# Three feed-forward blocks of a graph network, taken by halves of the tokens instead of whole

## The diff under test

Norm, turn, scaling, up, GELU, down and end statistics are done for tiles 0 and 1, then for tiles 2 and 3. A step of the feed-forward now has two hidden chunks of one half: the up products are twice as many with 256 columns each, the GELU is two pairs of 256 columns for one of 512, the down products are as many and as wide as before. The turn of a half goes to one bank, `P1`. The second half is turned two steps into the feed-forward of the first. The statistics and the first dot products of the first half's end stand in the second half's steps. GpSimd takes each norm in two calls of two tiles. `WARM` is empty, the whole `ORDER` is another one, and the load of the first weights signals another semaphore.

```diff
-WARM = {("rank", 1, 1): 6, ("rank", 1, 2): 3, ("row", 0): 2, ("row", 1): 8, ("row", 13): 2, ("row", 15): 2,
...
-        ("weigh", 0, 4, 3): 2, ("weigh", 1, 4, 0): 1}
+WARM = {}
...
+            def turn_half(s, u, half):
+
+                free.wait("P1")
+                keep_warm(PB[1], "turn", s, u, half)
+                if half:
+                    pe.wait_ge(y_rest[s], rest_before(s, u + 1))
+                else:
+                    pe.wait_ge(y_ready[s], y_before(s, u + 1))
+                for c in range(ND):
+                    for t in tiles_of(half):
+                        at = c * D + t % 2 * P
+                        last = nc.tensor.transpose(PB[1][:, at:at + P], Y[:, t, c * P:c * P + P], ident[:, :])
+                last.then_inc(yT_ready[s], 1)
+                free.by("P1", (lo_ready[s], h_before(u) + 2 * half + 2))
...
+                        for i in range(2):
+                            c = p % 4 * 2 + i
+                            for k in range(ND):
+                                w = slice(k * HID + c * P, k * HID + c * P + P)
+                                last = mm3(U[p % 2][:, i * D:i * D + D], WH[:, W_UP + l, w], WL[:, W_UP + l, w],
+                                           *hT(s, k, half * D, D), i == 0 and k == 0, k == ND - 1)
...
-                        for dst in (GH[:, c % RING, :], G32[:, c % 2, :]):
-                            nc.scalar.activation(dst, U[c % 2][:, :], ACT.Gelu,
-                                                 bias=b1_col[:, l, c:c + 1]).then_inc(g_ready[s], 1)
-                            yield
...
+                        for i in range(2):
+                            c = p % 4 * 2 + i
+                            for dst in (GH[:, p % RING, i * D:i * D + D], G32[:, p % 2, i * D:i * D + D]):
+                                nc.scalar.activation(dst, U[p % 2][:, i * D:i * D + D], ACT.Gelu,
+                                                     bias=b1_col[:, l, c:c + 1]).then_inc(g_ready[s], 1)
+                            yield
...
+                        if p == 6:
+                            end_statistics(0)
+                        if p == 7:
+                            end_scaled(0)
+                        if p == 8:
+                            end_rows(0)
+                        yield
+                    end_statistics(1)
+                    yield
+                    end_scaled(1)
+                    end_rows(1)
                     yield
```

More of the change, by code:

```diff
@@ L394, in turn_banks @@
         def turn_banks(s, u):
-            return (PB, "P") if s and u == 0 else (GB, "G") if not s and u == 2 else (U, "U")
+            return (PB, "P") if s and u == 0 else (U, "U")
         def front_bank(s, n):
@@ L418, in dots_of, with halved, tiles_of, var_before @@
         def dots_of(use):
-            return DOTS + (DOTS + 1) * use
+            return DOTS + (DOTS + 2) * (use - 1)
+        def halved(u):
+            return 2 <= u < 8
+        def tiles_of(half):
+            return range(2 * half, 2 * half + 2)
+        def var_before(u):
+            return sum(4 if halved(n) else 2 for n in range(u))
+        def rstd_before(u):
+            return sum(2 if halved(n) else 1 for n in range(u))
+        def shift_before(u):
+            return sum(2 if halved(n) else 1 for n in TURN_OF if n < u)
+        def h_before(u):
+            return sum(4 if halved(n) else 2 for n in TURN_OF if n < u)
+        def y_before(s, u):
+            return sum(NT if n not in TURN_OF else 3 if (s, n) == (0, 0) else 2 for n in range(u))
+        def rest_before(s, u):
+            return sum(1 if (s, n) == (0, 0) else 2 for n in TURN_OF if n < u)
         def idle(n):
@@ L527, in project_v @@
                     yield
-            return warm, keep_warm, mm3, turn, h_ready, hT, to_T, to_N, project_qk, project_v
+            return warm, keep_warm, mm3, turn, turn_half, h_ready, hT, to_T, to_N, project_qk, project_v
         def scalar_parts(act, free):
@@ L534, in rectified @@
                 v = TURN_OF[u]
-                free.wait(f"hT{s}")
+                for half in range(2):
+                    free.wait(f"hT{s}{half}")
                 for c in range(ND):
@@ L591, in moments, with half_moments @@
                 v.tensor_scalar(mean_neg[:, s, :], mv[:, s, :, 0], -1.0, None, ALU.mult).then_inc(var_ready[s], 1)
+            def half_moments(s, u, half, src):
+                n = 2 * NT * u + NT * half
+                c = slice(2 * half, 2 * half + 2)
+                for t in tiles_of(half):
+                    v.bn_stats(stats[:, s, t, :], src(t)).then_inc(stat_done[s], 1)
+                for t in tiles_of(half):
+                    dve.wait_ge(stat_done[s], n + t % 2 + 1)
+                    v.bn_aggr(mv[:, s, t, :], stats[:, s, t, :]).then_inc(stat_done[s], 1)
+                dve.wait_ge(stat_done[s], n + NT)
+                v.tensor_scalar(ve[:, s, c], mv[:, s, c, 1], EPS, None, ALU.add).then_inc(var_ready[s], 1)
+                v.tensor_scalar(mean_neg[:, s, c], mv[:, s, c, 0], -1.0, None, ALU.mult).then_inc(var_ready[s], 1)
             def norm(s, u, src, dst=Y):
-                dve.wait_ge(rstd_ready[s], u + 1)
+                dve.wait_ge(rstd_ready[s], rstd_before(u) + 1)
                 if dst is Y:
@@ L616, in project_qk @@
                     .then_inc(qk_lo[s], 1)
-            return masks, copy_mask, statistics, moments, norm, rectified, project_qk
+            return masks, copy_mask, statistics, moments, half_moments, norm, rectified, project_qk
         def bcast(src):
@@ L888, in later @@
                         yield from rank1(s, l)
-                        yield from idle(len(tail_steps))
-                        norm(s, 2 + 2 * l, XN[s])
-                        yield
-                        yield from idle(1 + len(turn_steps))
-                        yield from idle(len(forward_steps))
-                        norm(s, 3 + 2 * l)
+                        yield from idle(9)
+                        norm(s, 2 + 2 * l, XN[s], 0)
+                        yield from idle(4)
+                        norm(s, 2 + 2 * l, XN[s], 1)
+                        yield from idle(len(halved_tail_steps) + len(entry_steps) - 13)
+                        yield from idle(9 + 15)
+                        norm(s, 3 + 2 * l, None, 0)
+                        yield from idle(len(forward_steps) - 24)
+                        norm(s, 3 + 2 * l, None, 1)
                     norm(s, 8, X[s])
@@ L1222, in tail, with entry @@
                         yield
+                def entry(s, u):
+                    turn_half(s, u, 0)
+                    yield from idle(len(entry_steps))
                 def forward(s, l):
[L1225 to L1235, removed]
-                        last.then_inc(up_ps[s], 1)
-                        free.by(f"U{c % 2}", (g_ready[s], 2 * (NC * l + c + 1)))
@@ L1239, in seed, with up @@
[L1239 to L1245, removed]
+                    def up(p):
+                        half = p // 4
+                        free.wait(f"U{p % 2}")
+                        if p in (0, 1, 4):
+                            keep_warm(U[p % 2], "up", s, l, p)
+                        if p % 4 == 0:
+                            n = h_before(2 + 2 * l) + 2 * half + 2
+                            pe.wait_ge(lo_ready[s], n)
+                            pe.wait_ge(hi_ready[s], n)
+                        for i in range(2):
[4 more added lines that the diff above has]
+                                           *hT(s, k, half * D, D), i == 0 and k == 0, k == ND - 1)
+                        last.then_inc(up_ps[s], 1)
+                        free.by(f"U{p % 2}", (g_ready[s], 4 * (NC * l + p + 1)))
@@ L1246, in seed @@
+                    def seed(half):
+                        free.wait(f"Y{half}")
+                        pe.wait_ge(t_ready[s], 4 * l + 2 * half + 2)
+                        for t in tiles_of(half):
                             for k in range(ND):
                                 last = nc.tensor.matmul(
-                                    YB[t // 2][:, (t % 2) * D + k * P:(t % 2) * D + k * P + P], tT[:, k, t * P:t * P + P],
+                                    YB[half][:, (t % 2) * D + k * P:(t % 2) * D + k * P + P], tT[:, k, t * P:t * P + P],
@@ L1251, in seed, with down @@
                         last.then_inc(seed_ps[s], 1)
[L1253 to L1258, removed]
+                    def down(p, i):
+                        half, c = p // 4, p % 4 * 2 + i
+                        if c == 0:
+                            seed(half)
+                        pe.wait_ge(glo_ready[s], NC * l + p + 1)
+                        pe.wait_ge(g_ready[s], 4 * (NC * l + p + 1))
@@ L1259, in down @@
                         w = slice(c * D, c * D + D)
-                        for t in range(2 * half, 2 * half + 2):
-                            g = slice(t * P, t * P + P)
```

(112 more changed lines are left out.)

228 lines of the change are left out of this document (100 added, 128 removed).

## The computation

```python
x = node_features
for l in range(3):
    si = x @ attn_w[l, :d]
    sj = x @ attn_w[l, d:]
    scores = si[:, :, None] + sj[:, None, :] + attn_b[l]
    scores = jnp.where(scores >= 0, scores, 0.2 * scores)
    attn = jax.nn.softmax(jnp.where(mask, scores, -jnp.inf), axis=-1)
    agg = jnp.einsum('bij,bjd->bid', attn, x)
    h = layernorm(x + agg, g1[l], beta1[l])
    ff = jax.nn.gelu(h @ W1[l] + b1[l], approximate=False) @ W2[l] + b2[l]
    x = layernorm(h + ff, g2[l], beta2[l])
```

## Where the time went without the edit

| what | before |
|---|---|
| time, median of 3 runs | 434.19 us (433.81 to 434.54) |
| time of the profiled execution | 433.8 us |
| span of its slowest core | 432.1 us |
| spans of its 8 cores | 425.5 to 432.1 us |
| TensorE busy | 401.1 us, 93% |
| VectorE busy | 307.0 us, 71% |
| ScalarE busy | 255.7 us, 59% |
| GpSimd busy | 115.1 us, 27% |
| granted TensorE clock, mean of the slowest core | 0.966 |

### One profiled run, no edit

How to read it: one execution, slowest core, us unless ns; L and a number is a source line. 1 busy time by engine, 2 the same in 40 slices (tenths; PEclk the granted TensorE clock), 3 DMA queues, 4 the chain that set the end, 5 groups by cost and what they waited for, 6 DMA issues and landing times. The chain is left out here.

```text
span 432.1 us, 7937 instructions; the slowest of 8 cores (425.5 to 432.1 us)
## 1 busy us (share of the span) xinstructions
PE 401.1 (93%) x2797; PEld 251.5 (58%) x2797; DVE 307.0 (71%) x910; ACT 255.7 (59%) x459; POOL 115.1 (27%) x148
## 2 busy tenths in 40 slices
PE   6999999999999689999899999999999998999785
PEld 6344343345337356756576766757666674767674
DVE  4796658532846964796997678699738559979777
ACT  3244445655586389546767554857655546675785
POOL 5550101330413316731322423024310300221000
PEclk9995999899999779999999999999999999999898
DMA  8673374265823203421000200000000000000002
GB/s 222 163 191 74 99 190 118 33 170 101 149 87 49 49 1 99 49 58 42 2 1 2 80 18 2 0 2 1 3 2 0 2 2 1 2 0 2 2 0 99
DMA packets 22808, 23.38 MB, mean 54 GB/s; under 512 B 7136, under 2 KB 18544, under 8 KB 22512
## 3 DMA queue, kind: packets, MB, share of 16 engines
q1 hardware_dynamic: 18432, 19.57, 16.3%
q0 software_dynamic: 4208, 3.28, 5.8%
q10 hardware_dynamic: 128, 0.02, 0.0%
HBM read 22.96 MB, written 3.15 MB: 60 GB/s over the span
## 5 line engine op out<-in xcount | busy, mean ns | idle before, releaser
L1910 DVE TENSOR_TENSOR arena<-g_full,arena 128x512 f16<-128x512 f32 x48 | 34.1, 717 | 47.1 <-ACT g_full L1560 33.2
L1560 ACT ACTIVATE arena<-U,b_col 128x512 f16<-128x512 f32 x48 | 33.0, 687 | 37.3 <-PE U L459 33.5
L1392 ACT ACTIVATE arena<-U 128x512 f32<-128x512 f32 x64 | 36.2, 598 | 30.0 <-PE U L946 29.9
L457 PE MATMUL Y<-weights_hi,arena 128*128 128x256 f16 x192 | 52.3, 273 | 0.5 <-DVE arena L1910 0.5
L438 POOL TENSOR_TENSOR rstd<-ve,minus_half 128x4 f32<-128x4 f32 x20 | 22.2, 1112 | 114.9 <-DVE mean_neg L591 114.8
L459 PE MATMUL Y<-weights_hi,arena 128*128 128x256 f16 x192 | 52.3, 273 | 0.0
L458 PE MATMUL Y<-weights_lo,arena 128*128 128x256 f16 x192 | 52.3, 273 | 0.0
L457 PE MATMUL U<-hT_hi,weights_hi 128*128 128x512 f16 x112 | 43.7, 390 | 3.5 <-DVE hT_lo L1650 2.2
L457 PE MATMUL G<-arena 128*128 128x256 f16 x160 | 43.7, 273 | 2.5 <-DVE arena L1955 1.5
L458 PE MATMUL G<-arena 128*128 128x256 f16 x160 | 43.6, 273 | 0.0
L459 PE MATMUL G<-arena 128*128 128x256 f16 x160 | 43.6, 273 | 0.0
(11 more groups left out here) (292 smaller groups left out, 977.3 us busy)
## 6 DMA issues: line engine op xcount, KB each, us to landing
arena<-in_L_gnn_W SPq DMA_DIRECT2D x5, 1024.0 KB, 5.5
weights_hi<-in_L_gnn_W POOLq DMA_DIRECT2D x6, 512.0 KB, 6.6
qk_parts<-arena SPq DMA_DIRECT2D x8, 256.0 KB, 3.0
arena<-qk_parts SPq DMA_DIRECT2D x12, 128.0 KB, 4.0
z<-in_adj SPq DMA_DIRECT2D x1, 1024.0 KB, 9.3
probs<-in_adj SPq DMA_DIRECT2D x1, 1024.0 KB, 8.5
mask_self<-in_L_gnn_W SPq DMA_DIRECT2D x1, 1024.0 KB, 5.4
out<-x SPq DMA_DIRECT2D x4, 256.0 KB, 2.1
```

Of the source, the lines that this page charges most:

```text
L457: nc.tensor.matmul(dst, ah, bh, start=start, stop=False, skip_group_check=True)
L1392: nc.scalar.activation(PT[:, i % (2 * HG), :], U[i % 2][:, :], ACT.Exp, scale=SCALE)\
L1560: nc.scalar.activation(dst, U[c % 2][:, :], ACT.Gelu, bias=b1_col[:, l, c:c + 1]).then_inc(g_ready[s], 1)
L1910: v.tensor_tensor(GL[:, c % RING, :], G32[:, c % 2, :], GH[:, c % RING, :], ALU.subtract)\
```

## Forecast, written ahead of the run

TensorE was taken to bound the kernel where the change acts, busy 229.47 of 240 us from 160 to 400 us. Sum: 434.2 - 9 (halves) + 5 (clock) = 430 us, 8 times in 10 between 420 and 442.

## On the chip

The edit cost 1.1% of the run time.

| | before | after |
|---|---|---|
| time, median (lowest to highest, 4 runs each) | 434.29 us (433.81 to 434.54) | 439.04 us (437.84 to 439.78) |
| ratio, 95% interval | 1 | 1.0108 (1.0082 to 1.0135) |
| span of the slowest core | 432.1 us | 436.9 us |
| mean of the 8 cores: TensorE idle between its first and last product | 25.9 us | 45.8 us |
| mean of the 8 cores: 115 unread products of 0.215 us | 24.7 us | none |

The change made the kernel slower by 1.1%. Idle and half-rate times are worked out from the records of all eight cores, as the gaps between products and the length of the stretches granted at 1.2 instead of 2.4 GHz (the last of these stretches runs some 2 us past a core's last instruction, before and after alike).

A forecast was written before the change was run, and what follows sets the result against it.

The forecast's parts named there:

- its stated way to the other side: Attention-stage waits of 2 to 5 us bring half clock: 15 to 20 us lost, ending at 442 us; slower, chance 0.38.
- some 27 us between 160 and 400 us: TensorE's unread products (about 17 us) and idle time (10.5 us) there: the most another order could win.
- The halves win 9 us: Feed-forward end and entry lie half under products of the same stream; 9 us counted, a third of the 27.
- the latency that was saved: At the end and entry of six feed-forwards, 3 to 5 us less each, much already under the other stream.
- Waits left bare cost one loss of clock, 5 us: Remaining waits are no longer filled; one loss like that between 140 and 160 us, at clock 0.74, costs 5 us.
- GELUs of 256 columns take 450 to 500 ns, and lie off the path: ScalarE gets 20 to 30 us busier, off the path while it is busy 149 of 240 us.
- Up products of 256 columns cost under 2 us: On TensorE, two of 256 columns take 0.22 us for 0.21, under 2 us for 288 pairs.
- GpSimd's powers, needed twice as often, lie beside the other half's products: GpSimd's power calls, 1112 ns each, are needed twice as often but run beside matmuls of the other half.

The follow-up runs named there:

- the bare old kernel: The kernel before with its table of unread products empty, nothing else changed: 432.53 us beside 431.16, ratio 1.0027 (0.9998 to 1.0055).

## Looking back

### Why the prediction was wrong

The forecast was 430 us, faster; measured were 439.04 us for 434.29. That lies between the forecast and its stated way to the other side, 442 us. Its steps:

- **TensorE bounds this region, and its unread products and idle time, some 27 us between 160 and 400 us, are waits that a better order can win.** In part. Idle plus unread time did stand at 50.6 us on the mean core for the whole kernel. But the old kernel with only the unread products taken out has 44.4 us idle and takes 1.0027 (0.9998 to 1.0055) of the time. So the waits of the old order are 44 us, and that is what the change had to shorten.
- **The halves win 9 us, as the end and the entry of a feed-forward lie under its own products.** This is the step that failed: they won nothing. The changed kernel is idle 45.8 us (45.9 when profiled again), for 44.4 in the old order without unread products. Where the change acts, from the first attention's first row of scores to the last down product, a core waited 30.0 us on the mean in the changed kernel and 25.6 us in the old order without unread products; with them, idle and unread time were 30.6 us. Idle and unread time of the whole kernel fell by 4.8 us, and taking the unread products out of the old order alone lowers them by 6.2. So the halves with their order made the waits there 4.4 us longer, where 9 us less were counted.
- **The main cause of the outcome**, then, is that the new order has no fewer waits than the old one without its unread products, and more of its products run at half rate. As means of the cores, 24.7 us of unread products went and 19.9 us of idle time came, which wins 4.8 us; products at half rate grew from 14.0 to 28.2 us, an estimated loss of 7.1 us; 1.3 us more are in the products, where the twice as many up products are, and 0.3 us behind the last one. Together that is the 3.9 us by which the mean span grew (429.0 to 432.9). The slowest core grew by 4.8 us.
- **Why the latency that was saved did not shorten the waits.** For the waits that were followed, it is taken from the other stream, as both share VectorE and the order puts one's half end ahead of the other's score sums. In the changed kernel the end of a first half (statistics, scaling, dot products on VectorE) stands among the steps of the second half. With the second stream's half end put back behind its last down product, the waits of 3.9 and 3.2 us ahead of the first stream's turned tiles went to zero, and waits of 0.6 us of the second stream grew to 5.2 and 5.0 us; the ratio was 1.0132 beside 1.0101 of the changed kernel on the same chip, with intervals that overlap. Early or late, the wait mostly changes its place; the forecast counted the saved latency and no price for the place on VectorE. This is shown for one of the two streams. It shows why there was no gain there, not that the early end is what lost time: putting it back won nothing.
- **VectorE was left out of the sum.** Over the whole span of the slowest core it was busy 322.4 us for 307.0. On core 1 from 186 to 230 us it was busy 38.38 of 44 us before and 40.03 after, with TensorE at 41.14 and 32.49, or 36.88 in the old kernel without unread products.
- **Waits left bare cost one loss of clock, 5 us.** The mechanism was right and the size too small. With products of 512 columns starting 0.43 us apart at half rate for 0.215 us at full rate, half of the added time at half rate is an estimate of the loss: 7.1 us in the changed kernel (products at half rate 28.2 us for 14.0; 34.9 us when profiled again, which would be 10.5). The old kernel without its unread products lost an estimated 5.8 us in this way (25.6 us for 14.0) and still took only 1.4 us more, because 24.7 us of unread products went for 18.5 us of idle time. So the other side of the forecast, 15 to 20 us lost by the clock, did not come in its size, though its direction did.
- **GELUs of 256 columns take 450 to 500 ns, and lie off the path.** The size was right (482 ns). The place depends on the order: made narrow alone in the old kernel they cost 1.0109 (1.0068 to 1.0151), in the changed kernel making them wide again gave 1.0090 (1.0064 to 1.0117) for 1.0108 and 1.0101, some 0.1 to 0.2%. So in the half-wise order they lay nearly off the path, as forecast.
- **Up products of 256 columns cost under 2 us.** The size was right: alone 1.0005 (0.9975 to 1.0035), and the mean span of the cores was 0.9 us longer. The working was not, as 0.22 us for 0.21 in 288 pairs is 2.9 us; the two starts are nearer to each other than their rounded figures.
- **GpSimd's powers, needed twice as often, lie beside the other half's products.** That held: GpSimd was busy 120.0 us for 115.1, and in the changed blocks no wait of TensorE was ended by it.

What stays open: how the remaining 0.8% over the old kernel without unread products (1.0108 / 1.0027) divides between the halves and the new `ORDER`, which can't be run apart, since an order counts the steps of its form. The longest wait of the changed kernel, 4.6 us ahead of the second stream's first turned tile, was ended by ScalarE's softmax (`probs`, L1601) and stayed 4.6 us with the second stream's half end put back; no edit aimed at it. The first attention began 4.6 us earlier in the changed kernel (110.1 for 114.7 us after TensorE's first product), while from there to the last down product it took 242.9 us for 232.3, or for 234.0 in the old kernel without unread products. Some of that is other work moved in (26 products more than the 288 that the narrow form adds, about 3 us), so the two stretches aren't the price of the halves by themselves.

### What to carry to other kernels

- Before work is split so that a stream is sooner ready, look at the engine that does the split part in the same stretch: here, with VectorE at 87 to 91% busy, an earlier start for one stream was a later one for the other. Move the part back alone and see whether the wait leaves or walks.
- Unread products in idle time are not slack on top of idle time: run the kernel without them first, and take its waits as the base. And put none behind a wait for the bank that they write to: 17 products there added their 5.4 us to a wait of 3.9.
- Split a change of time into idle time, products at full and at half rate, and unread products. A small sum can hide large terms: 5.8 us lost by the clock and 6.2 us won by work left out made a difference of 1.4 us or none.
- A narrower call that is free in one order can cost 1% in another; measure it in the order in which it will run.

### What the runs showed of the hardware

- Two forms of VectorE's work took about twice as long while GpSimd was busy. On core 1 of the changed kernel the dot product over 256 columns took 0.83 and 0.88 us at 193.97 and 194.74 us, and two calls of the scaling 1.70 us at 192.24, with GpSimd at work from 190.61 to 196.15; with GpSimd idle they took 0.42 us (at 206.55) and 0.88 us (at 205.64). The timelines of the two engines:

```profile
190.61 3.05 POOL L823 TENSOR_TENSOR weights_lo<-arena,weights_hi 128x256 f16<-128x256 f32 x3 [1.51 <-DMA arena<-in_L_gnn_W]
192.24 1.70 DVE L1859 SCALAR_TENSOR_TENSOR arena<-arena,rstd,beta_bc 128x256 f32<-128x256 f32 x2
...
194.49 1.66 POOL L823 TENSOR_TENSOR weights_lo<-arena,weights_hi 128x256 f16<-128x256 f32 x2
194.74 0.88 DVE L1845 CUSTOM_DVE_ANT_0 z<-arena,a_bc 128x256 f32<-128x256 f32 x1
...
205.64 0.88 DVE L1859 SCALAR_TENSOR_TENSOR arena<-arena,rstd,beta_bc 128x256 f32<-128x256 f32 x2
206.55 0.42 DVE L1845 CUSTOM_DVE_ANT_0 probs<-arena,a_bc 128x256 f32<-128x256 f32 x1
```

Over the whole kernel the dot products that write to `z` averaged 585 ns for 465 before. The Trainium skill (SBUF — State Buffer, Who interferes with whom) says that a VectorE instruction with two SBUF inputs contends with a GpSimd instruction that reads SBUF; the rows agree.
- Half-rate time and lost time are far apart: 12.9 us more at half rate in the bare old kernel came with at most 2.4 us of time (the upper end of 1.0055). Part of it falls on idle time, and the unread products saved go against the rest. Among executions of one kernel on one chip, too, a core that had 1 us more at half rate was only 0.16 to 0.38 us longer (the slope over the spans and clocks of all cores, for each of the kernels run).
- With half rate granted, products of 512 columns stood 0.41 to 0.43 us apart from start to start, and 0.21 to 0.22 us with full rate.
